# Projections and long convolutions of a hybrid attention layer joined in one Block, in another order

## The edit

Both stages stand in one Block, in one function. K and v (and q in k's place later) have accumulators of their own. TensorE puts the products for beta between the projections of q, takes the Gram matrices and sums of squares in another order, each half of the channels by itself, and has 10 `keep_warm` matmuls there in place of 32. The copies of v are started for each half of the channels when that half's SiLU is done (32 transfers of half the size in place of 16), and the long convolutions wait for the copies of their half. The triangular solution is one piece that waits for its own data, and it no longer stands between the two stages for the other engines. Its scratch (the product) lies in another place. The semaphores of the joined stage are kept apart, and those of a later stage are lent by it.

```diff
-    vT, acc = channel_major(m.delta_tm), channel_major(m.ev[:])
+    vT = channel_major(m.delta_tm)
+    accs = [channel_major(m.k_tm[:]), channel_major(m.v_tm), channel_major(m.k_tm[:])]
...
+            def copies(a):
+                sp.wait_ge(s.silu, HALVES + a + 1)
+                for sh in range(SHIFTS):
+                    for g in range(P // CG):
+                        sp.dma_start(rep[CG * sh:CG * (sh + 1), a * (P // CG) + g, PAD + sh:PAD + L],
+                                     vT[CG * g:CG * (g + 1), a, 0:L - sh]).then_inc((s.rep0, s.rep1)[a], 16)
+
             sp.wait_ge(s.padded, 2)
-            sp.wait_ge(s.silu, 2 * HALVES)
-            for sh in range(SHIFTS):
-                for g in range(P // CG):
-                    sp.dma_start(rep[CG * sh:CG * (sh + 1), g::P // CG, PAD + sh:PAD + L],
-                                 vT[CG * g:CG * (g + 1), :, 0:L - sh]).then_inc(s.rep, 16)
-
+            copies(0)
+            copies(1)
             sp.wait_ge(s.a, T)
             for b in range(BLOCKS):
                 part = slice(CHUNK * b, CHUNK * (b + 1))
                 sp.dma_start(bounce[0, b].rearrange("g r c -> r g c"),
                              by_blocks(A, P)[part, :, part]).then_inc(s.blocks_out, 16)
-            sp.wait_ge(s.rep, 16 * SHIFTS * (P // CG))
+            sp.wait_ge(s.rep0, 16 * SHIFTS * (P // CG))
             sp.wait_ge(s.blocks_out, 16 * BLOCKS)
...
             block_a = substitution_tensors(m)[0]
             sp.wait_ge(s.turned, T)
-            sp.dma_start(block_a, bounce[0].rearrange("b g r c -> (b g) r c")).then_inc(s.blocks, 16)
+            sp.dma_start(block_a, bounce[0].rearrange("b g r c -> (b g) r c")).then_inc(lc.blocks, 16)
+
+            sp.wait_ge(lc.inverse, 1)
+            sp.dma_start(bounce[1].rearrange("b g r c -> (b g) r c"), X).then_inc(lc.inverse_out, 16)
+            sp.wait_ge(lc.inverse, 2)
+            sp.dma_start(bounce[2].rearrange("b g r c -> (b g) r c"), XT).then_inc(lc.inverse_out, 16)
...
+            def sums_of_squares(i, a):
+                pe.wait_ge(s.squared, HALVES * i + a + 1)
+                for t in range(T):
+                    first = SS[i].start + t * H + 2 * a
+                    last = nc.tensor.matmul(ps[:, SUMS, first:first + 2], sq[i][:, a, t * P:(t + 1) * P], k.ones2[:],
+                                            start=(i == 0 and a == 0 and t == 0), stop=True, skip_group_check=True)
                 last.then_inc(s.sums, 1)
+
...
+                            if c == HALVES - 1:
+                                last.then_inc(s.proj, 1)
+                            if i == 2:
+                                betas(HALVES * (u - 8) + c)
+            pe.wait_ge(s.silu, HALVES)
+            gram(0)
+            pe.wait_ge(s.pre, 3 * HALVES * NB)
+            gram(1)
+            sums_of_squares(0, 0)
+            gram(2)
+            sums_of_squares(0, 1)
             pe.wait_ge(s.tanh, 1)
-            sums_of_squares(0)
-
-            pe.wait_ge(s.pre, 3 * HALVES * NB)
-            for u in range(T // 2):
-                if u == 3:
-                    pe.wait_ge(s.a, 2)
-                for j in range(2):
-                    t = 2 * u + j
-                    for h in range(H):
-                        part = slice(DH * (h % 2), DH * (h % 2) + DH)
-                        kt = m.kT[part, h // 2, t * P:(t + 1) * P]
-                        col = (2 * j + h // 2) * P
-                        last = nc.tensor.matmul(ps[:, GRAM[u] + h % 2, col:col + P], kt, kt,
-                                                start=(j == 0 and h < 2), stop=True, skip_group_check=True)
-                last.then_inc(s.gram, 1)
+            keep_warm(nc, k, ps[:, AB, :], 6)
+            pe.wait_ge(s.a, 2)
+            gram(3)
+            pe.wait_ge(s.ss, 1)
+            for a in range(HALVES):
+                sums_of_squares(1, a)
             to_token_major(0)
-            keep_warm(nc, k, ps[:, 7, :], 4)
-            pe.wait_ge(s.ss, 1)
-            sums_of_squares(1)
             to_token_major(1)
-            keep_warm(nc, k, ps[:, 7, :], 14)
+
+            keep_warm(nc, k, ps[:, AB, :], 4)
+            pe.wait_ge(s.padded, 2)
+            pe.wait_ge(s.a, T)
+            pe.wait_ge(s.ss, 2)
+            for u, (c, a, n) in enumerate(units):
+                steps, base = ((MID_STEPS, 0), (LOCAL_STEPS, MID_STEPS))[c]
+                if u in (0, NB):
+                    pe.wait_ge((s.rep0, s.rep1)[a], 16 * SHIFTS * (P // CG))
+                if u >= 4:
+                    pe.wait_ge(lc.evac, u - 3)
...
+                        last = nc.tensor.matmul(
+                            ps[CG * g:CG * (g + 1), 4 + u % 4, :], k.stack[:, (base + j) * GROUPS + gg, :],
+                            rep[:, gg, PAD + n * BANK - SHIFTS * j:PAD + (n + 1) * BANK - SHIFTS * j],
+                            start=(j == 0), stop=(j == steps - 1))
+                last.then_inc(lc.conv, 1)
+                if u % 4 == 3:
+                    c = u // 4
+                    pe.wait_ge(lc.evac, u + 1)
+                    for v in range(T // 2):
+                        pe.wait_ge(*((lc.tm, v + 1) if c else (s.tm, T)))
...
             def first_tap(i, a):
                 act.wait_ge(s.padded, 1)
-                if i == 0:
-                    act.wait_ge(io.stored, 16 * NB)
                 act.wait_ge(s.pre, (i * HALVES + a + 1) * NB)
-                if i:
-                    act.wait_ge(s.silu, HALVES * (i - 1) + a + 1)
-                nc.scalar.activation(acc[:, a, :], pre[:, i % 2, a, 0:L], ACT.Copy,
+                if i == 2:
+                    act.wait_ge(s.silu, a + 1)
+                nc.scalar.activation(accs[i][:, a, :], pre[:, i % 2, a, 0:L], ACT.Copy,
                                      scale=k.cw[:, TAPS[i], a, 0:1]).then_inc(s.tap, 1)
...
+            for i in range(2):
+                for a in range(HALVES):
+                    evacuate(i, (a,))
+                    first_tap(i, a)
+            silu(0)
             for a in range(HALVES):
-                evacuate(0, (a,))
-                first_tap(0, a)
-            evacuate(1)
-            for a in range(HALVES):
-                silu(0, (a,))
-                first_tap(1, a)
-            square(0)
-            evacuate(2)
+                evacuate(2, (a,))
+                first_tap(2, a)
+                silu(1, (a,))
+                square(0, a)
             act.wait_ge(s.beta, 1)
             nc.scalar.activation(m.beta[:], ps[:, AB, BETA], ACT.Tanh, scale=0.5).then_inc(s.tanh, 1)
             for a in range(HALVES):
-                silu(1, (a,))
-                first_tap(2, a)
-            silu(2)
+                silu(2, (a,))
+                square(1, a)
             to_token_major(0, m.k_tm[:])
-            square(1)
             to_token_major(1, m.v_tm)
...
             dve.wait_ge(s.padded, 1)
-            convolve(0)
-            convolve(1)
+            for i in range(3):
+                convolve(i)
 
             dve.wait_ge(s.tanh, 1)
             settle(nc.vector.tensor_scalar(m.beta[:], m.beta[:], 0.5, 0.5, ALU.mult, ALU.add))
-            dve.wait_ge(s.sums, 1)
-            nc.vector.tensor_scalar(m.ss[:, 0, :], ps[:, AB, SS[0]], 1e-12, None, ALU.add).then_inc(s.ss, 1)
+            dve.wait_ge(s.sums, HALVES)
+            nc.vector.tensor_scalar(m.ss[:, 0, :], ps[:, SUMS, SS[0]], 1e-12, None, ALU.add).then_inc(s.ss, 1)
             dve.wait_ge(s.ss, 1)
             settle(nc.vector.reciprocal(m.negd[:], m.ss[:, 0, :]))
             settle(nc.vector.tensor_tensor(m.negd[:], m.negd[:], m.beta[:], ALU.mult))
             settle(nc.vector.tensor_scalar(m.negd[:], m.negd[:], -1.0, None, ALU.mult))
-            for half in range(HALVES):
-                convolve(2, (half,))
-                for u in (2 * half, 2 * half + 1):
-                    dve.wait_ge(s.gram, u + 1)
-                    for odd in range(2):
-                        nc.vector.tensor_tensor(
-                            by_blocks(A, P)[:, 2 * u * H + odd:(2 * u + 2) * H:2],
-                            ps[:, GRAM[u] + odd, :].rearrange("p (g n) -> p g n", n=P),
-                            bc(m.negd[:, 2 * u * H + odd:(2 * u + 2) * H:2], P), ALU.mult).then_inc(s.a, 1)
-            dve.wait_ge(s.sums, 2)
-            nc.vector.tensor_scalar(m.ss[:, 1, :], ps[:, AB, SS[1]], 1e-12, None, ALU.add)
-            dve.wait_ge(s.blocks, 16)
+            for u in range(T // 2):
+                dve.wait_ge(s.gram, u + 1)
+                for odd in range(2):
+                    nc.vector.tensor_tensor(
+                        by_blocks(A, P)[:, 2 * u * H + odd:(2 * u + 2) * H:2],
+                        ps[:, GRAM[u] + odd, :].rearrange("p (g n) -> p g n", n=P),
+                        bc(m.negd[:, 2 * u * H + odd:(2 * u + 2) * H:2], P), ALU.mult).then_inc(s.a, 1)
+            dve.wait_ge(s.sums, 2 * HALVES)
```

(191 more changed lines are left out.)

80 lines of the change are left out of this document (removed).

## The program it belongs to

```python
q = silu(dw_causal_conv(x @ Wq, conv_q_w))      # 4 taps; k and v alike
beta = sigmoid(x @ Wb)
q, k = l2norm(q), l2norm(k)
kb = k * beta
T = where(tri_strict, -(kb @ k.T), 0)            # in chunks of 32 tokens
for i in range(1, 32):                           # triangular solution, row by row
    T[i, :i] += T[i] @ T[:, :i]
T = T + eye(32)
local_out = dw_causal_conv(v, local_w)           # 7 taps
mid_out = dw_causal_conv(v, mid_w)               # 25 taps
...
u, w = T @ (v * beta), T @ kb                    # then the delta rule over the chunks
```

## The kernel as it stood

| what | value |
|---|---|
| time, median of 3 (lowest to highest) | 8861.51 us (8845.52 to 8883.07) |
| the profiled execution: its own time, its span | 8927.58 us, 8925.8 us |
| granted TensorE clock, mean of the span | 0.908 of full speed |
| busy, share of the span | TensorE 89%, VectorE 54%, ScalarE 38%, GpSimd 16% |

### Profiler output for the unedited kernel

One profiled execution on the slowest core, in us unless ns is written; L12 is line 12 of the kernel. 1 busy time (PEld: TensorE's weight loads), 2 busy tenths in 40 slices (PEclk: granted clock), 3 DMA queues, 4 the chain that ended last, 5 costly groups with the idle time before them and its releaser, 6 DMA issues. The chain is left out here.

```text
span 8925.8 us, 126662 instructions
## 1 busy us (share of the span) xinstructions
PE 7957.2 (89%) x50126; PEld 4852.6 (54%) x50126; DVE 4850.3 (54%) x9442; ACT 3374.7 (38%) x6843; POOL 1452.7 (16%) x2145
## 2 busy tenths in 40 slices
PE   6898988999889898889988899898898888988889
PEld 4646455464554646546465464654646546465464
DVE  4455655546555565555555555555465554655546
ACT  2252432524325253342533425334252342524425
POOL 2102111021210212102121121211212112121111
PEclk8898989989889998998989999899998998989989
DMA  2011110201112011120211202111021110211102
GB/s 68 13 30 30 30 43 17 39 18 30 43 20 40 13 30 43 22 41 10 35 38 24 40 10 35 38 30 37 7 35 38 30 42 2 39 33 30 43 1 39
DMA packets 333562, 268.90 MB, mean 30 GB/s; under 512 B 209281, under 2 KB 272129, under 8 KB 332857
## 3 DMA queue, kind: packets, MB, share of 16 engines
q1 hardware_dynamic: 332908, 260.02, 15.2%
HBM read 48.66 MB, written 42.02 MB: 10 GB/s over the span
## 5 line engine op out<-in xcount | busy, mean ns | idle before, releaser
L1725 ACT ACTIVATE sa_pt<-ps 128x512 f32<-128x512 f32 (+3 forms) x3072 | 1283.6, 492 | 804.9 <-PE ps L1714 649.0
L1646 DVE TENSOR_REDUCE sa_nm<-ps 128x2 f32<-128x1024 f32 (+4 forms) x1280 | 1388.0, 1113 | 347.2 <-PE ps L1627 147.5
L1710 PE MATMUL ps<-sa_qs,sa_ks 99*128 99x512 bf16 (+3 forms) x3072 | 851.1, 334 | 56.0 <-ACT sa_pt L1725 40.3
L312 PE MATMUL ps<-identb 128*128 128x512 bf16 x2912 | 708.7, 395 | 10.5 <-ACT dr_z L997 10.5
L1627 PE MATMUL ps<-sa_ks,sa_qs 96*128 96x512 bf16 (+3 forms) x2560 | 636.3, 323 | 47.6 <-DVE sa_nm L1646 30.0
L1735 PE MATMUL ps<-sa_pt,sa_va 128*17 128x512 f32 (+3 forms) x6144 | 641.8, 491 | 0.0
L1710 PEld LDWEIGHTS ps<-sa_qs,sa_ks 99*128 99x128 bf16 x3072 | 289.2, 98 | 616.4 <-ACT sa_pt L1725 411.6
L677 PE MATMUL ps<-rep,stack 128*32 128x512 f32 x4608 | 530.2, 620 | 65.7 <-PEq L414 65.7
L584 DVE SCALAR_TENSOR_TENSOR x<-pre,cw,x 128x1024 f32<-128x1024 f32 x288 | 367.0, 1283 | 297.6 <-ACT x L546 290.2
L312 PEld LDWEIGHTS ps<-identb 128*128 128x128 bf16 x2912 | 290.3, 103 | 349.7 <-issue 66.2
L280 POOL TENSOR_TENSOR rstd<-vare,mhalf 128x2 f32<-128x2 f32 x260 | 180.9, 696 | 1791.4 <-DVE vare L272 1791.4
(11 more groups left out here) (341 smaller groups left out, 14874.5 us busy)
## 6 DMA issues: line engine op xcount, KB each, us to landing
sa_qs<-sa_parts SPq DMA_DIRECT2D x288, 128.0 KB, 5.3
sa_ks<-sa_parts SPq DMA_DIRECT2D x288, 128.0 KB, 6.3
x<-in_x SPq DMA_DIRECT2D x17, 1024.0 KB, 5.6
rep<-paths SPq DMA_DIRECT2D x64, 256.0 KB, 4.3
bounce<-paths SPq DMA_DIRECT2D x32, 512.0 KB, 2.6
out_y<-x SPq DMA_DIRECT2D x32, 512.0 KB, 3.0
rep<-paths SPq DMA_DIRECT2D x64, 255.8 KB, 5.4
rep<-paths SPq DMA_DIRECT2D x64, 255.5 KB, 6.5
```

Source lines behind the costliest of these rows:

```text
L312: nc.tensor.matmul(scratch, k.identb[:, 0:P], k.identb[:], start=True, stop=True)
L1646: nc.vector.tensor_reduce(nm[:, g % 2, op.c, op.t, op.j:op.j + op.heads], cols, AX.X, ALU.max, negate=True).then_inc(s.slot_free, 1)
L1710: last = nc.tensor.matmul(bank[:, off:], ks[0:QROWS, g % NBUF, j, kt * P:(kt + 1) * P], qs[0:QROWS, g % NBUF, j, n * BANK + off:(n + 1) * ...
L1725: nc.scalar.activation(pt[:, gs % 2, j, off:BANK], ring_bank(ring_use(gs, j))[:, off:], ACT.Exp, scale=RATIO).then_inc(s.ring_out, 1)
```

## Forecast, written ahead of the run

It took a chain through all engines, once in each of 16 sequences, as the bound, with TensorE waiting at the Blocks' boundary. Terms of 6 and 5 us gave 11 per sequence, 176 in all: 8861 to about 8685 us, range 8620 to 8800.

## Measured

Faster: a run takes 2.8% less time than it did.

The changed kernel takes 8610.09 us (median of 8 runs, 8593.99 to 8639.16) where the kernel before takes 8862.05 us (8 runs, 8845.52 to 8886.87): ratio 0.9715, 95% interval 0.9698 to 0.9732. That is 252 us less, 15.7 us in each sequence. The profiled execution took 8604.8 us, and its span is 8603.0 us at a mean granted clock of 0.926.

What follows compares the result with a forecast made beforehand.

Steps and rivals of the forecast that it cites:

- The boundary costs TensorE 7.3 us: Between TensorE's last transposes (1796.1 us) and the long convolutions (1803.4): one Block removes some 6 us per sequence.
- Of 11 us of VectorE's waits ahead of the boundary, 5 come through: VectorE's waits for v's first tap (4.8 us) and sums of squares (6.2) shrink; TensorE's own work then bounds; 5 us gained.
- VectorE's chain starts some 6 us sooner and its wait of 6 us shrinks: First column to last scaling of v, 43.6 us: starts some 6 us earlier; its 6.0 us wait for ScalarE's square shrinks.
- both chains end about 11 us sooner: End of the joined stage: TensorE's and VectorE's chains both end about 11 us earlier in each of 16 sequences.
- The data come after the transposes of v: Start of VectorE's chain: its data follow TensorE's transposes of v, hence come some 6 us earlier.
- The danger: 32 halves hold the queue for 31 us: DMA queue: halves hold it 31 us, not 15.6; blocks queue behind, VectorE starts some 7 us later; about 8910 us.
- Fewer warming matmuls may cost some of the clock: TensorE's clock: fewer warming matmuls may lower it somewhat; no size given.

Runs made afterwards that it cites:

- run 4: Not a run: in "they run 4 at a time" it is a verb, said of the products for beta between matmuls with 512 columns; no measured time.

## Review

### Why the prediction was wrong

**The main cause.** The kernel became 252 us faster, and most of it lies in the stage of the projections and long convolutions: in the profiled executions it takes 107.6 us per sequence before and 93.0 after, 233 us less in 16 sequences. The path that ends the stage changed sides. Before, TensorE could start the long convolutions only when VectorE had solved six columns; VectorE then waited 6 us at the end for a value that hangs on these convolutions. After, TensorE runs ahead, and VectorE's chain (from the first column of the triangular solution to its last product) alone ends the stage: it starts when the diagonal blocks arrive and needs 37.3 us. This is shown from both sides: with TensorE held for six columns again the changed kernel took 8721 us and VectorE's chain 43.9 us, and the old kernel with the Blocks joined alone took 8752 us, with a chain of 37.3 us. And when the blocks were issued on another queue and came 2.4 us sooner, the stage became 2.4 us shorter and the kernel took 8570 us, while TensorE waited. By steps: the Blocks joined alone took 109 us off, the new order with the separate accumulators 63 more, and the copies in halves another 79, each known to some 30 to 40 us.

Point by point:

- *The boundary costs TensorE 7.3 us, of which about 6 go.* Right: from the end of its transposes to the first convolution it now takes 0.8 us, so 6.5 went.
- *Of 11 us of VectorE's waits ahead of the boundary, 5 come through, since TensorE's own work then bounds.* This is the step that failed: a term of the sum that was mis-sized. On the mean of 16 sequences TensorE's transposes of v end 10.3 us sooner (59.7 to 49.4 us after the projections' start), twice the 5 us. With the Blocks joined alone they ended at 60.0, and with the new order and accumulators but whole copies at 50.0, so order and accumulators did it. The work from the last product for beta or projection to the end of these transposes took 22.7 us where it took 32.2: idle time fell from 4.5 to 0.1 us, 18 warming matmuls became 6, the sums of squares took 9.9 us in place of 12.0 and the Gram matrices 5.1 in place of 6.3. The granted clock of this stretch stayed at 0.72. The estimate took that work for a bound near its old duration.
- *VectorE's chain starts some 6 us sooner and its wait of 6 us shrinks; both chains end about 11 us sooner.* The mechanism was right, the sizes were not. The chain starts 7.8 us sooner on the mean and 6.6 us of waits in it are gone, so it ends 14.4 us sooner. The two terms stood side by side in the prediction; added up in full they would have given 12, but the total was taken from TensorE's chain, which no longer ends the stage. TensorE reached the convolutions 16.9 us sooner and then waited, 4.4 us in the fourth sequence, since ScalarE had to wait for VectorE.
- *The data come after the transposes of v.* Wrong: in the fourth sequence the transposes ended at 48.4 us, the load of the blocks left at 51.2. The blocks themselves, behind the copies on one queue, came last, as they did in 14 of the 16 sequences. So of the 10.3 us by which the transposes came sooner only 7.8 reached the first column.
- *The danger: 32 halves hold the queue for 31 us.* They held it 21.8 us, and the blocks did stand behind them for 7.1 us. But the price was below zero: with whole copies the changed kernel took 8689 us in place of 8610. The halves start 4.5 us sooner on the mean, both forms take 23 us from the first issue to the last landing, and the load of the blocks left 3.9 us sooner with halves.
- *Fewer warming matmuls may cost some of the clock.* This did not show: with 22 fewer per sequence the granted clock of the stage is 0.89 on the mean of 16, where it was 0.86. No run changes their number alone.

The prediction of 8685 us was right in direction and 75 us too high; its range began 10 us above the median measured. How the 252 us divide between the stage and the rest is known only roughly. The two profiled executions lie 323 us apart, since that of the kernel before was 66 us above its median: 233 us of them lie in the stage, 89 in the rest of the sequences. The code there is the same, and its mean time per sequence went with its granted clock (445.4 us at 0.920 before, 439.9 us at 0.932 after); that the clock is the whole of it is not shown.

### What to carry to other kernels

When a barrier between two stages is taken away, add up each engine's chain by itself to the end of the joined stage, with all its terms, and forecast the later one; here the chain that the barrier held back was no longer the one that ended the stage. Price a transfer that others queue behind by the time until its bytes have landed, not by its issues alone: here the copies cut in two, of which the first half started sooner, let the blocks behind them land 3.9 us sooner, though the number of issues doubled. Look at who waits for whom at the end of the stage before and after: a wait that changes direction tells which engine to shorten next.

### What the runs showed of the hardware

**The clock fell in dense work.** The granted clock of TensorE fell while TensorE had hardly any idle time. Slices of 2.5 us of the kernel before (columns: stretch, length, busy us of TensorE, weight loads, VectorE, ScalarE, GpSimd, then granted clock, DMA share, GB/s):

```profile
1759.36:1761.86 2.50, 2.50 (x23) 2.36 (x22) 2.46 (x3) 2.50 (x4) 0.00 (x0) 1.00 0.00 0
1761.86:1764.36 2.50, 2.21 (x14) 2.12 (x13) 2.43 (x3) 1.78 (x5) 0.00 (x0) 0.58 0.00 0
1764.36:1766.86 2.50, 2.50 (x14) 2.50 (x13) 0.58 (x2) 2.39 (x3) 0.00 (x0) 0.50 0.00 0
```

and of the changed one, where the same products for beta stand between the projections of q:

```profile
1698.66:1701.16 2.50, 2.50 (x16) 1.71 (x16) 2.43 (x3) 2.24 (x4) 0.00 (x0) 1.00 0.36 80
1701.16:1703.66 2.50, 2.50 (x39) 2.38 (x38) 1.96 (x2) 2.42 (x4) 0.00 (x0) 1.00 0.91 208
...
1713.66:1716.16 2.50, 2.50 (x13) 2.50 (x13) 0.16 (x1) 0.00 (x0) 0.00 (x0) 0.50 0.91 206
```

Before, the clock fell to its lower level, 1.2 GHz, while 32 matmuls with 4 output columns, the products for beta, ran in a row; so it did in 14 of the 16 sequences. After, they run 4 at a time between matmuls with 512 columns, and the clock fell during them in none of the 16. It fell next in the sums of squares (2 columns each): in those of q in the sequence shown and one other, in those of k in the other 14. In these 14 TensorE had no idle time from its projections of q to the fall, in the two others 1.2 us. At the two levels 32 of those sums take 7.0 us (at 0.50) and 16 of them 1.95 us (at 1.00). The Trainium skill, "TensorE: Matmul & The Clock Gate", section "Part 1: The HAM clock gate", names two levels for the gate, half and full; the slices agree: they read 0.50 or 1.00 but for those in which the level changed. No run of this study changed that order alone, so why it fell there stays open.

**The same issues took longer behind transfers that had not landed.** The four block transfers took 2.83 us to issue behind the half copies, which land 2.4 us after their issue, and 7.97 us behind whole ones, which land after 6.6 us. The duration of an issue on the queue is not a property of that transfer alone.
